# Moving the second norm's variance, the last addition and the pooled frames' low part in VectorE's order

## The edit

Only VectorE's list changes. `g_variance` moves from the front of the next step (tile s - 6) to three jobs behind `g_moments` in the same step (tile s - 5). `mixed`, which writes `y`, moves behind `pT_low`; `qk_centred` is empty in all steps but one.

```diff
                 at(-5, g_statistics)
                 at(-2, normalised)
-                at(-6, g_variance)
                 at(-4, attn_low)
-                at(-6, mixed)
                 at(0, qk_centred)
                 at(0, pT_low)
+                at(-6, mixed)
                 at(-2, half_sums)
                 at(-4, o_weight_low)
                 at(-1, rope_sine)
@@
                 at(-5, g_moments)
                 at(-1, h_moments)
                 at(0, embed)
+                at(-5, g_variance)
                 at(0, qk_weight_low)
                 at(-5, h1T_low)
                 at(0, h_statistics)
```

## What the kernel has to compute

```python
h = mean_of_4_frames(x) ++ fourier_features(pos)     # 64 x 64 tokens
h = h @ W.T + b                                      # 256 features

def layernorm(x): return (x - mean(x)) / sqrt(var(x) + 1e-5)

q, k, v = split(layernorm(h) @ Wqkv, 3)              # 16 heads of 16
q, k = unit_length(rope(q)), unit_length(rope(k))    # eps 1e-6
h = h + softmax(q @ k.T / sqrt(16)) @ v @ Wo + bo

y = real(ifft(fft(layernorm(h)) @ w_freq)) + bias
h = h + y
```

## Baseline

| | |
|---|---|
| median of 3 runs | 303.65 us (303.31 to 304.68) |
| the profiled execution | 303.77 us, span 302.2 us |
| TensorE busy (matmul) | 277.6 us, 92% of the span |
| VectorE busy | 232.6 us, 77% |
| ScalarE busy | 184.2 us, 61% |
| GpSimd busy | 185.9 us, 62% |
| GpSimd idle ahead of `g_rs`, waiting for VectorE's `g_ve` | 60.1 us in 32 waits |

### Its profile

One profiled execution on the slowest core, in us unless ns is written; L12 is line 12 of the kernel. 1 busy time (PEld: TensorE's weight loads), 2 busy tenths in 40 slices (PEclk: granted clock), 3 DMA queues, 4 the chain that ended last, 5 costly groups with the idle time before them and its releaser, 6 DMA issues.

```text
span 302.2 us, 12283 instructions
## 1 busy us (share of the span) xinstructions
PE 277.6 (92%) x4506; PEld 237.1 (78%) x4506; DVE 232.6 (77%) x715; ACT 184.2 (61%) x456; POOL 185.9 (62%) x235
## 2 busy tenths in 40 slices
PE   7669878999999979999999999999999999999783
PEld 7359756788888768888888888788888888888663
DVE  0544767888888876888888889888888888888654
ACT  2234486666667647666676666667776666676531
POOL 2464346577666646676666666677766776664422
PEclk9957999999999988999999999999999999999999
DMA  7932221022222222221221222222222200000011
GB/s 252 387 116 72 72 74 60 11 89 70 72 67 77 76 89 91 86 68 57 78 80 69 87 87 87 87 87 87 87 87 87 84 28 21 18 20 11 15 36 52
DMA packets 11553, 24.01 MB, mean 79 GB/s; under 512 B 1340, under 2 KB 7038, under 8 KB 11518
## 3 DMA queue, kind: packets, MB, share of 16 engines
q1 hardware_dynamic: 10032, 22.02, 21.8%
q10 hardware_dynamic: 1486, 1.51, 1.5%
HBM read 19.34 MB, written 4.19 MB: 78 GB/s over the span
## 4 chain that ended last, share of the span: by engine, by line
POOL 31%; issue 28%; PE 16%; DVE 4%; ACT 1%; POOLq 1%; DVEq 1%; ACTq 0%
PE banks L672 10%; POOL by_cos L274 8%; POOL pair_sum L231 7%; POOL h_bf L267 5%; POOL h_bo L262 5%; POOL pooled L237 4%; PE banks L678 2%; PE banks L787 2%; PE banks L775 2%; POOL g_rs L255 2%; POOL h_rs L250 1%; PE banks L798 1%; DVE o_n L602 1%; DVE pT_lo L509 1%; ACT hT_hi L357 0%
## 5 line engine op out<-in xcount | busy, mean ns | idle before, releaser
L255 POOL TENSOR_TENSOR g_rs<-g_ve,minus_half 128x1 f32<-128x1 f32 x32 | 17.5, 548 | 60.1 <-DVE g_ve L623 60.1
L672 PE MATMUL banks<-w_hi,hT_hi 128*128 128x512 f32 (+1 forms) x128 | 49.4, 386 | 3.1 <-DVE hT_lo L516 2.0
L387 ACT ACTIVATE qk<-banks 128x512 f32<-128x512 f32 x32 | 19.2, 599 | 51.6 <-PE banks L672 51.6
L419 ACT ACTIVATE e<-banks 128x1024 f32<-128x1024 f32 x32 | 32.9, 1028 | 26.0 <-PE banks L775 26.0
L274 POOL TENSOR_TENSOR by_cos<-qk,const 128x512 f32<-128x512 f32 x32 | 41.1, 1285 | 6.5 <-ACT qk L387 6.5
L231 POOL TENSOR_TENSOR pair_sum<-x_in 128x512 f32<-128x512 f32 x32 | 41.7, 1302 | 5.2 <-DMA x_in<-x 5.2
L672 PE MATMUL banks<-w_hi,hT_lo 128*128 128x512 f32 (+1 forms) x128 | 43.8, 342 | 0.0
L672 PE MATMUL banks<-w_lo,hT_hi 128*128 128x512 f32 (+1 forms) x128 | 43.8, 342 | 0.0
L787 PEld LDWEIGHTS banks<-v_one,e 64*64 64x64 f32 x2048 | 33.1, 134 | 7.5 <-issue 7.3
L250 POOL TENSOR_TENSOR h_rs<-eps_t,minus_half 128x1 f32<-128x1 f32 x32 | 17.5, 548 | 34.1 <-DVE eps_t L550 34.1
L787 PE MATMUL banks<-v_one,e 64*64 64x17 f32 x2048 | 36.4, 208 | 1.9 <-issue 1.7
(11 more groups left out here) (89 smaller groups left out, 795.0 us busy)
## 6 DMA issues: line engine op xcount, KB each, us to landing
x_in<-x SPq DMA_DIRECT2D x32, 512.0 KB, 3.5
out<-y SPq DMA_DIRECT2D x32, 128.0 KB, 1.7
w_raw<-w_qkv SPq DMA_DIRECT2D x1, 512.0 KB, 4.5
dft_sb<-dft ACTq DMA_DIRECT2D x1, 384.0 KB, 3.5
w_raw<-w_tok ACTq DMA_DIRECT2D x1, 256.0 KB, 4.7
w_raw<-w_qkv SPq DMA_DIRECT2D x1, 256.0 KB, 5.9
w_freq<-w_re ACTq DMA_DIRECT2D x1, 256.0 KB, 8.5
w_raw<-w_o SPq DMA_DIRECT2D x1, 256.0 KB, 8.9
```

What stands on the lines that cost most here:

```text
L255: nc.gpsimd.tensor_tensor(g_rs[:, m % RING], g_ve[:, m % RING], minus_half[:], ALU.pow).then_inc(g_rs_ok, 1)
L419: nc.scalar.activation(e[:, m % RING].rearrange("p r c a t -> p r (c a t)"), ps_scores.rearrange("p r c a t -> p r (c a t)"), ACT.Exp, sca ...
L672: mm = nc.tensor.matmul(ps, a[:, c, :], w[:, c, first:first + width], start=(c == 0 and k == 0), stop=(c == C - 1 and k == 2))
```

## Forecast, written ahead of the run

It took TensorE, nearly always busy and briefly stopped by VectorE's fixed list, as the bound: 0.45 less 0.22 us leaves 0.23 a step, about half lost, so 0.11 us in 26 steps, about 3 us: 300.6 us, 8 in 10 between 296.0 and 304.6.

## Measured

Run time went down by 0.71%.

The changed kernel takes 301.71 us (301.44 to 302.08), the kernel before, beside it, 303.78 us (303.31 to 304.68): a ratio of 0.9929, 95% interval 0.9903 to 0.9956.

The account below looks back on a forecast made before the run.

Parts of the forecast that it names:

- the shorter wait for `pT_lo`: TensorE's weight loads, 26 waits of 0.33 us each: `pT_lo` can start about 0.45 us earlier, TensorE using at most 0.33.
- the wait for `g_rs` ends: VectorE ahead of `y`: 28 waits for GpSimd's power, 14.5 us in all, end because `g_ve` is computed a step earlier.
- VectorE's idle time moves to `pT_lo`: VectorE: much of its idle time only moves from ahead of `y` to ahead of `pT_lo`, which waits for ScalarE's `pT_hi`.
- TensorE hardly waits for `pT_lo` any more: TensorE's weight loads: `pT_lo` comes about 0.45 us earlier, against 26 waits of 0.33 us each, 8.6 us in all.
- paid for as waits for `hT_lo`: TensorE at `hT_lo`: `y` (0.40 us) and `g_ve` (0.14) ahead of it exceed the 0.32 us cushion by 0.22 us.
- the 0.23 us a step that was left: Each steady step: 0.45 us earlier `pT_lo` less 0.22 us excess ahead of `hT_lo`; new waits there take about half.
- 0.11 us won in each of 26 steps, about 3 us: Steady steps: what remains of 0.23 us a step after new waits for `hT_lo` take about half.
- The strongest other way that was named: `pT_hi` comes too late for `pT_lo` to gain; 0.22 us paid in 26 steps, 309.4 us; slower overall given 0.17.

## Afterwards

### Why the time was near the prediction, and its mechanism was not

- **What made the changed kernel faster is one avoided stop of TensorE in the first pass of the loop, not the shorter wait for `pT_lo`.** Before the change TensorE stands still there for 1.74 us (1.46 us in a second trace), partway through attention times values, and works at a granted clock of 0.50 afterwards; that step takes 11.17 us. With the change the stop is 0.43 us, the clock stays at 1.00, and the step takes 8.88 us: 2.29 us, against 2.07 us between the medians and 1.7 us between the traced spans. With the loop's loads of `x` cut from 512 to 32 KB (64 of 1,024 columns, the rest left out) the order of before loses its long stop too and takes 300.95 us, the changed order, so cut, 301.46 us: with no long stop to avoid, the change wins nothing.

- **Why the order of VectorE's list moves that stop.** The DMA queue marked `instruction` brings code in packets of 16 KB. In the kernel before, the window from 106 to 109 us holds a store of `y` and behind it a load of `x`, and a packet of code begins only at the load's end, at 109.07 us:

```profile
DMA packets 279, 0.65 MB, mean 217 GB/s; under 512 B 24, under 2 KB 152, under 8 KB 279
q1 hardware_dynamic: 279, 0.65, 69.8%
```

```profile
DMA packets 10, 0.02 MB, mean 19 GB/s; under 512 B 8, under 2 KB 8, under 8 KB 9
q8 instruction: 1, 0.02, 5.6%
```

  The second fence is the window from 109 to 110.1 us. In the changed kernel the packet is in the window from 107.4 to 108.8 us, beside the load of `x`, which begins there:

```profile
q1 hardware_dynamic: 87, 0.36, 76.9%
q8 instruction: 1, 0.02, 5.8%
```

  SyncE issues the store of `y` and the next load of `x` in one list, so `y` sets when both go out: `y` ends at 104.98 us and the packets begin at 106.0 in the kernel before, 105.74 and 106.8 with the change. With `y` behind `pT_lo` the load begins about 0.8 us later (107.52 instead of 106.75 us), and the code packet is on its way at 107.5, just ahead of the load, instead of 109.1 us. With the variance alone moved, `y` is early, and the stop is back with 1.74 us; with `y` alone moved it is 0.15 us. In all three traces with a long stop the packet begins in the last 0.1 us of the load, 0.6 to 0.75 us before TensorE stops; in the changed kernel it begins 2.27 us before.

  That the load makes the stop long is shown by cutting it. That the stop is TensorE waiting for this code is inferred from the packet, which ends 1.34 us before TensorE goes on in the kernel before and 1.41 us before it in the changed one; no run changed the code itself. That in the kernel before the code was asked for after the load had begun is inferred too. The Trainium skill, "Runtime: NRT & Kernel Launch", section "Instruction fetch mechanics", says that code comes in blocks of 16 KiB over a DMA queue of its own and that crossing a block is mostly hidden. The page of the profile agrees with the size (23 packets, 0.38 MB), but this crossing was not hidden.

- **That the wait for `g_rs` ends, that VectorE's idle time moves to `pT_lo`, and that TensorE hardly waits for `pT_lo` any more: right.** `y` had waited 14.5 us for `g_rs` in 28 waits and no longer does; `pT_lo` starts 0.03 us behind `pT_hi` in the step read instead of 0.50, and waits 30.3 us for it in 32 waits; the weight loads' wait for `pT_lo` fell from 8.6 us in 26 waits to 2.9 in 3.

- **That `y` and `g_ve`, moved ahead of `hT_lo`, would be paid for as waits for `hT_lo`, and that these would take only half of the 0.23 us a step that was left: wrong, and this is the step that failed.** VectorE does not come late there: after the change `hT_lo` itself waits 9.8 us for ScalarE's `hT_hi` in 28 waits (1.3 us in 4 before), and TensorE waits for `hT_lo` twice, 2.0 us, as before. The payback is at the attention scores. They overwrite the banks of PSUM that `y` and the sine product of the rotation read, and the change puts `y` between `pT_lo` and the sine product. In one step of the changed kernel the chain that ended last reads (start us, us, what):

```profile
154.93 1.03 PE banks L672 x8
155.96 0.28 issue
156.23 0.70 PE banks L775 x32
```

  The sine product ends at 155.99 us, and the scores (L775) start behind it. From 150 to 250 us the weight loads waited 3.1 us in 12 waits for `pT_lo` before; after, 4.9 us in 12 waits ahead of the scores:

```profile
PEld banks L775 <- issue: 4.9, 12, 0.5
```

- **The sum, 0.11 us won in each of 26 steps, about 3 us: near the outcome by luck.** The usual step went from 8.04 to 8.09 us, the 19 steps behind the first pass from 154.09 to 154.50 us. The time forecast, 300.6 us, lies near the 301.71 us measured because the stop, of which the prediction knew nothing, happens to give about as much.

- **What the forecast should have asked is where the moved work lands.** The idle time ahead of `pT_lo` (0.67 us in the step read) has room for `y` (0.39 us from its start to the next). With the variance alone moved, `y` fills that idle time, the usual step falls to 7.79 us and the time to 298.12 us, even with the long stop. So the early variance is worth a quarter of a microsecond a step, and moving `y` behind `pT_lo` gives all of it back.

- **The strongest other way that was named, 309.4 us through waits for `hT_lo`**, did not come about: `hT_lo` held TensorE up no more than before.

### What to carry to other kernels

When an operation is moved in an in-order list, look for every later job of another engine that waits for it or for what it now delays, here the scores through their shared banks, and not only for the wait that is to be shortened. Idle time that ends at another engine's result is room: work put ahead of such a wait costs nothing, the same work put behind it delays all that follows (here a usual step of 7.79 us against 8.09). Before a gain of under 1% is put down to the order of the list, compare the steps one by one; here a single step gave 2.29 us, and the 19 steps behind it went the other way by 0.41 us.

### What the runs showed of the hardware

The long stop, which goes with a late packet of code, made one step 2.29 us longer here, while this change of order made the 19 steps behind it differ by 0.41 us in all. In the six traces that have the stop, TensorE goes on 1.24 to 1.42 us after the 16 KB packet of code has ended (by the records of the instruction queue: before 1.34, its second trace 1.24, changed 1.41, with the variance alone moved 1.38, with `y` alone moved 1.31, before with small loads 1.42 us), whatever the length of the stop (0.15 to 1.74 us). In the first pass of the loop a stop of 1.74 or 1.46 us after dense work was followed by about 3.4 us at a granted clock of 0.50 in all three traces that have it, one of 0.43 us by none. The length of the stop does not settle it: near the end of the run TensorE stops for 1.46 us ahead of 283.90 us in the kernel before, and the clock stays at 1.00; with `y` alone moved it stops for 1.46 us ahead of 282.23 us, and the clock falls to 0.50.
